# Six of the first layer's nine weight chunks split in the context stage, and a reordered start of the feed-forward part

### What does this kernel compute?

```python
x = x + xattn(ctx_1024, latents=_layernorm(x))   # ctx: 8192 x 512, 8 heads of 64
#   xn, ln = layer_norm(ctx), layer_norm(latents); q = ln @ Wq
#   k, v = xn @ Wkv (rotary on k) and ln @ Wkv, concatenated: 8704 rows
#   softmax(q k^T / 8) v @ Wo
x = x + layers(_layernorm(x))                    # 8 layers:
#   q, k, v = x@Wq+bq, x@Wk+bk, x@Wv+bv; Q, K = elu+1
#   KV = sum(K*v), Ksum = sum(K) over tokens; V = Q*KV/(Q*Ksum + 1e-6)
#   x = layernorm(gelu(V@Wo + bo) + x)           # over 512
#   x = layernorm(gelu(gelu(x@Wf1 + bf1) @ Wf2 + bf2) + x)   # 512 -> 2048 -> 512
x = x + experts(_layernorm(x))
```

### What was edited?

ScalarE copies 24 of the 36 pieces (chunks 3 to 8: `wv`, `wo` and the four of `wf1`) at the end of context blocks 3, 5, 7, 9, 11 and 13, and GpSimd subtracts them; they pass through `res`, whose constant row for the attention is then written by VectorE in block 14. Pairs 1 and 2 of the attention have no pieces any more; pair 3 keeps its 12. SyncE's loop over the context blocks is unrolled. In the layers VectorE does `tile_bias` 2 and 3 ahead of the split of tile 1, ScalarE does the gelu of tile 2 ahead of tile 1's copy, and its four pieces of chunk `F2 + 3` stand behind hidden blocks 0, 1 and 2 in place of ahead of block 0.

```diff
 MAX_COLS = KB + 2
+EARLY_CHUNKS = 6
...
-                pool.wait_ge(consts, 6)
+                pool.wait_ge(consts, 4)
...
-                for n in range(2):
-                    v.memset(k.kh[n][HD:HD + 1], M_UNIT).then_inc(consts, 1)
...
                 t_ = nc.tensor
-                pe.wait_ge(consts, 6)
+                pe.wait_ge(consts, 4)
...
         passed = sem("c_passed")
+        units, w_in, w_hi, w_lo = (nc.alloc_semaphore(n) for n in ("c_units", "c_w_in", "c_w_hi", "c_w_lo"))
+        k.spare_semaphores += [units, w_in, w_hi, w_lo]
+        hi_pieces, lo_pieces = (w[:].rearrange("p a c n -> p (a c) n") for w in (k.wt_hi, k.wt_lo))
...
             return TT * b + (2 * TT if not isinstance(b, int) or b >= 3 else TT if b == 2 else 0)
+        def has_pieces(i, u):
+            return u == 1 and (not isinstance(i, int) or 1 <= i <= EARLY_CHUNKS)
+        def piece_at(i, n):
+            return bass.ds(4 * (XWO + STAGES - 1 + i) + n, 1)
...
                     if not before_end(i, u, 1):
+                        sp.wait_ge(w_lo, 4 * EARLY_CHUNKS)
...
                     sp.dma_start(k.v_store(b), vo[u]).then_inc(stored[u], 16)
-                over_blocks(sp, body)
+                    if u == 0 and 1 <= i <= EARLY_CHUNKS:
+                        if i > 1:
+                            sp.wait_ge(w_lo, 4 * (i - 1))
+                        sp.dma_start(k.res[:], k.first_weights(STAGES - 1 + i).rearrange("(c p) n -> p c n", p=P)).then_inc(w_in, 16)
+                for b in range(CTX_BLOCKS):
+                    body(b // 2, b % 2)
...
                         rstd_of(b + 2)
+                    if has_pieces(i, u):
+                        for n in range(4):
+                            pool.wait_ge(w_hi, 4 * i + n - 3)
+                            g.tensor_tensor(lo_pieces[:, piece_at(i, n), :], k.res[:, n:n + 1, :],
+                                            hi_pieces[:, piece_at(i, n), :], ALU.subtract).then_inc(w_lo, 1)
...
                         normalise(*after(i, u, 1))
+                    if isinstance(i, int) and (i, u) == (HALF_BLOCKS - 1, 0):
+                        dve.wait_ge(w_lo, 4 * EARLY_CHUNKS)
+                        for n in range(2):
+                            v.memset(k.kh[n][HD:HD + 1], M_UNIT).then_inc(units, 1)
...
                     values(i, u, 3)
+                    if has_pieces(i, u):
+                        act.wait_ge(w_in, 16 * i)
+                        for n in range(4):
+                            a.activation(hi_pieces[:, piece_at(i, n), :], k.res[:, n:n + 1, :], ACT.Copy).then_inc(w_hi, 1)
...
-                    if not 1 <= p < PAIRS:
-                        return
-                    if p > 1:
-                        sp.wait_ge(w_lo, PIECES * (p - 2) + CH * (n + 1))
-                    c = STAGES * (p - 1) + n
-                    w = ((k.xwo, k.wk[0], k.wq_l[0], k.wv[0], k.wo[0])[c] if c < 5
-                         else k.wf1[0, :, (c - 5) * D:(c - 4) * D])
-                    sp.dma_start(k.stage[:, n], w.rearrange("(c p) n -> p c n", p=P)).then_inc(w_staged, 16)
+                    if p == PAIRS - 1:
+                        sp.dma_start(k.stage[:, n], k.first_weights(n).rearrange("(c p) n -> p c n", p=P)).then_inc(w_staged, 16)
...
                     n = b - FIRST_PIECE - 1
-                    dve.wait_ge(w_hi, PIECES * (p - 1) + n + 1)
-                    at = bass.ds(4 * XWO + PIECES * (p - 1) + n, 1)
+                    dve.wait_ge(w_hi, n + 1)
+                    at = bass.ds(4 * XWO + n, 1)
...
                             if b == FIRST_PIECE + 1:
-                                dve.wait_ge(w_staged, 16 * STAGES * p)
+                                dve.wait_ge(w_staged, 16 * STAGES)
...
                         continue
-                    with dve.Fori(0, FIRST_PIECE + 1 if p else TURN) as b:
+                    with dve.Fori(0, TURN) as b:
                         block_work(p, b, False)
-                    if p:
-                        dve.wait_ge(w_staged, 16 * STAGES * p)
-                        with dve.Fori(FIRST_PIECE + 1, TURN) as b:
-                            block_work(p, b, True)
...
                     for b in range(TURN, KB):
-                        block_work(p, b, p > 0)
-                    if p:
-                        weight_low(p, KB)
+                        block_work(p, b, False)
...
                     n = b - FIRST_PIECE
-                    a.activation(hi_pieces[:, bass.ds(4 * XWO + PIECES * (p - 1) + n, 1), :],
+                    a.activation(hi_pieces[:, bass.ds(4 * XWO + n, 1), :],
...
                             if b == FIRST_PIECE:
-                                act.wait_ge(w_staged, 16 * STAGES * p)
+                                act.wait_ge(w_staged, 16 * STAGES)
...
                         continue
-                    with act.Fori(2, FIRST_PIECE if p else TURN) as b:
+                    with act.Fori(2, TURN) as b:
...
                             exponential(p, b, j)
-                    if p:
-                        act.wait_ge(w_staged, 16 * STAGES * p)
-                        with act.Fori(FIRST_PIECE, TURN) as b:
-                            for j in range(SUB):
-                                exponential(p, b, j)
-                            weight_high(p, b)
...
                                 negate_maxima(p + 1) if b == TURN else row_maxima(p + 1)
-                        if p:
-                            weight_high(p, b)
...
 SECOND_TILES = (7, 8)
+LAST_F2 = {0: (0, 1), 1: (2,), 2: (3,)}
...
                     tile_shift(l, 1, bc_attn)
-                    low(m0 + 1, 1)
...
                     tile_bias(l, 3, attn_out[3], bc_attn)
+                    low(m0 + 1, 1)
...
                     high(m0 + 0, 0)
+                    tile_gelu(l, 2)
                     high(m0 + 1, 1)
-                    tile_gelu(l, 2)
                     tile_gelu(l, 3)
-                    for n in range(4):
-                        chunk_piece(F2 + 3, n)
...
                         hidden(j)
+                        for n in LAST_F2.get(j, ()):
+                            chunk_piece(F2 + 3, n)
...
     k.load_k = load_k
+    k.first_weights = lambda c: ((k.xwo, k.wk[0], k.wq_l[0], k.wv[0], k.wo[0])[c] if c < 5
+                                 else k.wf1[0, :, (c - 5) * D:(c - 4) * D])
...
             return ctx.enter_context(nc.sbuf_tensor(name, shape, dt))
```

### Where does the old version spend its time?

How to read it: one execution, slowest core, us unless ns; L and a number is a source line. 1 busy time by engine, 2 the same in 40 slices (tenths; PEclk the granted TensorE clock), 3 DMA queues, 4 the chain that set the end, 5 groups by cost and what they waited for, 6 DMA issues and landing times. The chain is left out here.

```text
span 2293.7 us, 37795 instructions
## 1 busy us (share of the span) xinstructions
PE 2158.8 (94%) x12735; PEld 1091.0 (48%) x12735; DVE 1672.0 (73%) x2402; ACT 1101.9 (48%) x1720; POOL 969.0 (42%) x651
## 2 busy tenths in 40 slices
PE   5899999989999999998999999999999999999758
PEld 2444444433333333322475655657575665757333
DVE  7687777669999999999566757566675756666672
ACT  4122223234444545554564646556564655656343
POOL 0244344369999999876222204022221302122140
PEclk9999999999999999999999999999999999999979
DMA  3344544332432333321324232333423333332230
GB/s 116 134 141 145 180 142 156 128 111 86 131 103 83 119 108 106 112 81 56 122 93 133 94 115 84 129 102 117 132 74 111 101 117 96 129 120 86 84 111 19
DMA packets 159851, 252.71 MB, mean 110 GB/s; under 512 B 11506, under 2 KB 63986, under 8 KB 159730
## 3 DMA queue, kind: packets, MB, share of 16 engines
q1 hardware_dynamic: 159730, 250.96, 34.2%
HBM read 211.73 MB, written 36.70 MB: 108 GB/s over the span
## 5 line engine op out<-in xcount | busy, mean ns | idle before, releaser
L66 PE MATMUL l_mm<-l_xt_hi,wt_hi 128*128 128x256 f16 (+3 forms) x1568 | 413.8, 275 | 18.6 <-ACT hf L1691 11.5
L1335 POOL TENSOR_TENSOR l_rstd<-l_var_eps,neg_half 128x1 f32<-128x1 f32 x68 | 65.7, 966 | 839.1 <-DVE l_var_eps L1387 839.1
L67 PE MATMUL l_mm<-l_xt_lo,wt_hi 128*128 128x256 bf16 (+3 forms) x1568 | 413.5, 275 | 0.0
L68 PE MATMUL l_mm<-l_xt_hi,wt_lo 128*128 128x256 f16 (+3 forms) x1568 | 413.1, 275 | 0.0
L995 ACT ACTIVATE probs<-sc 128x1024 f32<-128x1024 f32 x272 | 275.7, 1023 | 251.7 <-PE sc L1086 197.8
L867 POOL TENSOR_TENSOR h_lo<-h_lo,probs 128x896 f32<-128x896 f32 x136 | 290.3, 2135 | 23.2 <-ACT probs L995 11.9
L867 POOL TENSOR_TENSOR wt_lo<-wt_lo,probs 128x896 f32<-128x896 f32 (+1 forms) x136 | 249.2, 1832 | 36.5 <-ACT probs L995 27.4
L1098 PE MATMUL pv<-probs,vb 128*64 128x512 f32 x1088 | 263.2, 605 | 0.0
L881 DVE TENSOR_REDUCE pmax<-mx 128x1024 f32 (+1 forms) x196 | 239.3, 1221 | 28.4 <-PE mx L1072 20.0
L68 PE MATMUL l_tok<-wt_hi,h_lo 128*128 128x512 f16 x576 | 218.3, 379 | 0.0
L1085 PE MATMUL sc<-q_hi,res 128*128 128x512 f16 x544 | 207.7, 382 | 9.2 <-ACT probs L995 7.2
(11 more groups left out here) (275 smaller groups left out, 3924.9 us busy)
## 6 DMA issues: line engine op xcount, KB each, us to landing
stage<-in_L_attn_Wf SPq DMA_DIRECT2D x64, 1024.0 KB, 5.2
keys<-wt_hi SPq DMA_DIRECT2D x136, 128.0 KB
res<-keys SPq DMA_DIRECT2D x68, 256.0 KB, 3.3
vb<-values SPq DMA_DIRECT2D x68, 256.0 KB, 5.6
stage<-in_ctx SPq DMA_DIRECT2D x16, 1024.0 KB, 9.8
values<-wt_lo SPq DMA_DIRECT2D x16, 1024.0 KB
stage<-in_L_ffn_f SPq DMA_DIRECT2D x16, 1024.0 KB, 5.3
res<-keys SPq DMA_DIRECT2D x68, 128.0 KB, 5.4
```

Of the source, the lines that this page charges most:

```text
L66: pe.matmul(out, lh, rh, start=first, stop=False, **kw)
L67: pe.matmul(out, lh, rl, start=False, stop=False, **kw)
L68: return pe.matmul(out, ll, rh, start=False, stop=last, **kw)
```

### How fast was the old version?

| what | before |
|---|---|
| time, median of 3 runs | 2298.01 us (2297.53 to 2298.12) |
| profiled execution: its time, its span | 2295.51 us, 2293.7 us |
| TensorE busy, share of the span | 2158.8 us, 94% |
| VectorE, ScalarE, GpSimd busy | 1672.0, 1101.9, 969.0 us |
| ScalarE copy of one piece in attention (L999), 36 of them | 620 / 622 / 632 ns (least / median / most) |
| VectorE subtraction of one piece in attention (L905), 36 | 677 / 679 / 1761 ns |
| GpSimd subtraction of one piece in the layers (L1346), 128 | 1147 / 1162 / 1609 ns |
| a 1 MB weight load into `stage`, issue to landing | median 5.3 us, longest 14.6 |
| TensorE's waits in 150 to 445 us (context) | 0.9 us in all |

### What was predicted before the run?

TensorE was taken to bound context and attention, with VectorE full where pairs 1 and 2 have pieces. 2298.0 - 7.6 (attention) - 10.4 (layers) + 1.5 (context) = 2281.5 us, 8 times in 10 between 2276 and 2288.

### Faster or slower?

New time over old: 0.9948, so faster.

The changed kernel takes 2284.7 us (median of 5 runs, 2283.38 to 2286.03) against 2297.53 us (2294.25 to 2298.12); the ratio is 0.9948, with a 95% interval of 0.9934 to 0.9963: about 12 us faster. The forecast was 2281.5 us, with a range of 2276 to 2288.

What follows compares the result with a forecast made beforehand.

Steps and rivals of the forecast that it cites:

- 6.6 us for pairs 1 and 2: Attention pairs 1 and 2: without 24 pieces TensorE regains 0.73 us per 20 us of about 90 us in either pair.
- the turns: Between the attention pairs, where VectorE arrives late too: may add 1 us of gain, making 7.6 us with the pairs.
- the charge of 1.5 us: Context: GpSimd's traffic may slow VectorE and hold the gapless TensorE by some tenths of a us six times.
- the time of the next block's first products: Context: 2.5 us of copies and 4.7 us of GpSimd work fall there, before GpSimd has its own work.
- the forecast's strongest rival: Context: GpSimd stretches VectorE 1 us per 24 pieces, the layers' wait only moves; 2314 us; slower was given 0.02.
- so the wait goes and does not come back: Layers: pieces behind blocks 0 to 2 let the first gelu start on time, ending TensorE's 1.4 us wait in each.
- the layers' term: Eight layers: removing TensorE's wait for the first hidden block's gelu gains 8 x 1.3 = 10.4 us.

### Why was the prediction right in its time, and where its steps failed?

**The main causes.** The change is 12 us faster because of two gains of about 10 and 9 us, less about 7 us for one wait that it brought in. The 10 us: VectorE was full in attention pairs 1 and 2, and the 24 weight subtractions left it. With one such subtraction per block put back on VectorE, and nothing else, the two pairs went from 301.7 to 311.6 us (311.7 before the change) and the kernel to 2295.3 us. The 9 us: in each layer VectorE takes the biases of token tiles 2 and 3 ahead of tile 1's split, and ScalarE the gelu of tile 2 ahead of tile 1's copy; with these two reorderings alone in the layers, and ScalarE's four piece copies left where they were before, the kernel took 2285.0 us; with the copies moved and the reorderings taken back it took 2292.9 us. The 7 us: before it can write the attention's constant row, VectorE waits in context block 14 for GpSimd's last pieces; with this write one block later the kernel took 2276.8 us in place of 2284.7 us, and the context's transposes spanned 374.5 us, as before the change, in place of 382.5 us.

**The attention: right mechanism, undersized.** The forecast was 6.6 us for pairs 1 and 2, from VectorE at 20.00 of 20 us and TensorE at 19.27, plus 1 us for the turns; measured were 10.0. The undersized term was the busy time, 3.7% idle. In the same windows of 20 us TensorE got through 88 or 89 instructions in place of 93, and a block of four steps took 9.21 us before and 8.72 us after, which is 5%; 5% of 2 x 90 us is 9 us. The end of a matmul is modelled, so a starved TensorE still shows as busy; the count of instructions and the length of a block were the better measures.

**The context: the charge of 1.5 us missed the real cost.** It was meant for GpSimd's subtractions slowing VectorE six times over. They cost nothing that shows: a block lasts 24.2 us with pieces and without. The charge left out the moved write of the constant row, which waits for the last piece. The piece subtractions of block 13 run from 429.0 to 433.5 us, in block 14, where the write stood; VectorE lost 5.35 + 1.8 us, TensorE 5.0 us, and its slow matmuls afterwards 1.8 us. The diff shows the wait, and the forecast had itself put the subtractions into the time of the next block's first products; it did not put the two together.

The Trainium skill (SBUF — State Buffer, "Who interferes with whom") says that a VectorE instruction contends with a GpSimd instruction that reads SBUF if it has two SBUF inputs, and not with at most one outside its two-port modes. The trace agrees as far as it goes: the products beside the pieces read PSUM and one big SBUF table (with a column of biases); VectorE's 128 of them took 740 / 744 / 752 ns (least / median / most) against 740 / 743 / 752 before the change, and the 24 subtractions of GpSimd took 1149 to 1162 ns, all alike. In the second layer, where VectorE's norm reads two big SBUF tensors (`res` and `bc_attn`), its two steps for tile 3 took 1.65 and 1.53 us beside GpSimd's subtractions, and for tile 2 just before them 0.74 and 0.75 us; a piece subtraction of GpSimd in the layers took up to 1609 ns. A stretch of VectorE by 1 us for each piece was what the forecast's strongest rival, 2314 us, went by; in the context it did not happen.

**The layers: right size by luck, wrong cause.** The forecast was 10.4 us from moving four piece copies of ScalarE behind hidden blocks 0 to 2, as these 2.18 us stood ahead of the gelu that TensorE waited 1.4 us for; it gave no value to the order of the tiles, which was in the same change. Measured were 9.1 us, but with the copies moved and the old order kept a layer took 132.15 us, as before (132.13). The wait for the gelu did go, and a wait for the norm of tile 3 of up to 1.2 us stood in its place. With the order changed and the copies left where they were a layer took 131.03 us, as with the whole change. The step that failed is "so the wait goes and does not come back": two chains were late by nearly the same amount, ScalarE's through the gelus and VectorE's through the sums of tiles 2 and 3, and both begin at VectorE's biases of these tiles, which stood behind a split that itself waited 2.10 us for ScalarE. VectorE's and ScalarE's order were changed together in every run, so what each is worth alone stays open. In the changed kernel up to 0.5 us of norm wait per layer is left: the waits for gelu and norm went from 12.5 us in all to 4.8, so the 1.4 us per layer could not be gained whole.

**The total** fell inside the range because the range was wide enough: the context was 6.5 us worse than its term and the layers 1.3 us, the attention 2.4 us better, and the stretches that had no term 0.9 us better in all. That the layers' term held, for another cause than the one it was worked out from, is luck. The differences in stretches without a term (pair 3 and the turn to the layers 2.0 us shorter, the experts 1.3 us longer) were not traced; none of the experiments was about them.

### What carries over to other kernels?

When work moves to an idle engine, list the waits that the move adds as well as the work: here 24 pieces were free and the one wait for the last of them cost 7 us, and one block more of distance removed it. Before you credit the removal of a wait, look at which other chain reaches the same engine next; if it is late by the same amount, only what lies ahead of both pays. And size a starved TensorE by instructions per window, or by the time from one start to the next of an instruction that comes once a block, rather than by its busy time.

### What did the runs show of the hardware?

- A gap of 5.0 us in TensorE was followed by matmuls at half speed: starts 0.43 us apart for 128x512, until 3.9 us after the gap, and a granted clock of 0.77 in the 10 us window (0.51 from 438.4 to 442.3 us). So the 5.0 us cost about 6.8. The Trainium skill (TensorE: Matmul & The Clock Gate, "Wait — 56ns, not 53.3ns?") gives 426.7 ns from start to start at N = 512 on the low clock, 1.2 GHz, and 215.7 ns on the high one; the trace agrees with both.
- Writing a constant into one partition of 1024 float16 took VectorE 0.91 us, and two in a row started 1.07 us apart; a 128x512 float32 subtraction took 0.68 us.
- At the start of attention TensorE waited 3.2 us for a load of keys before the change, 0.4 us after it, and 2.9 us in the run with only ScalarE's four pieces in the layers put back, whose attention is the same. The stretch from the last transposes of the context to the end of pair 0 differed by 0.9 us only (187.5, 186.6 and 187.5 us). A single profiled execution does not settle a difference in this wait.
